# A gated unit whose two gates accumulate on one PSUM bank, in a four-layer graph network

### What does this kernel compute?

```python
h = x
for _ in range(3):
    a_in  = einsum('nm,bmd->bnd', adj, h)
    a_out = einsum('nm,bmd->bnd', adj, h)
    av = concatenate([a_in, a_out], axis=-1)
    z  = sigmoid(lin(av, w3_w, w3_b) + lin(h, u3_w, u3_b))
    r  = sigmoid(lin(av, w4_w, w4_b) + lin(h, u3_w, u3_b))
    hv = tanh(lin(av, w5_w, w5_b) + lin(r * h, u5_w, u5_b))
    h  = (1 - z) * h + z * hv
return h
```

### What was edited?

U3 h stays in GQ. W4 a is accumulated onto it there, ScalarE takes the r tanh straight from the bank, then (W3 - W4) a is accumulated onto the same bank, which then holds U3 h + W3 a, and ScalarE takes the z tanh from it. W34 holds W3 - W4, worked out once at the start. The ScalarE copy of U3 h and both VectorE sums disappear, and their entries leave the order strings; the other entries keep their order. The matmuls of z now wait for the r tanh, those of v (W5 a) no longer wait for the r sum.

```diff
-        W3, W4, W5, U3, U5 = (pair(n, [128, KB, D]) for n in ("w3", "w4", "w5", "u3", "u5"))
+        W34, W4, W5, U3, U5 = (pair(n, [128, KB, D]) for n in ("w34", "w4", "w5", "u3", "u5"))
...
-            def hu_copy(g, n):
-                k_ = n % KB
-                act.wait_ge(hu_mm, step(g, n) + 1)
-                act.activation(hu[:, k_, :, :], feat(GQ)[:, k_, :, :], ACT.Copy).then_inc(hu_copied, 1)
-
             def r_tanh_part(g, n):
                 k_ = n % KB
-                act.wait_ge(r_sum, step(g, n) + 1)
-                act.activation(rt[:, k_, :, :], rt[:, k_, :, :], ACT.Tanh, bias=bias_r[:, k_:k_ + 1], scale=0.5).then_inc(r_tanh, 1)
+                act.wait_ge(r_mm, step(g, n) + 1)
+                act.activation(rt[:, k_, :, :], feat(GQ)[:, k_, :, :], ACT.Tanh, bias=bias_r[:, k_:k_ + 1], scale=0.5).then_inc(r_tanh, 1)
...
             def z_tanh_part(g, n):
                 k_ = n % KB
-                act.wait_ge(z_sum, step(g, n) + 1)
-                act.activation(zt[:, k_, :, :], zt[:, k_, :, :], ACT.Tanh, bias=bias_z[:, k_:k_ + 1], scale=0.5).then_inc(z_tanh, 1)
+                act.wait_ge(z_mm, step(g, n) + 1)
+                act.activation(zt[:, k_, :, :], feat(GQ)[:, k_, :, :], ACT.Tanh, bias=bias_z[:, k_:k_ + 1], scale=0.5).then_inc(z_tanh, 1)
...
+                dve.tensor_tensor(raw_3[0], raw_3[0], raw_4[0], ALU.subtract).then_inc(raw_ready, 1)
...
-            def r_sum_part(g, n):
-                k_ = n % KB
-                dve.wait_ge(r_mm, step(g, n) + 1)
-                dve.wait_ge(hu_copied, step(g, n) + 1)
-                dve.tensor_tensor(rt[:, k_, :, :], feat(GP)[:, k_, :, :], hu[:, k_, :, :], ALU.add).then_inc(r_sum, 1)
-
...
-            def z_sum_part(g, n):
-                k_ = n % KB
-                dve.wait_ge(z_mm, step(g, n) + 1)
-                dve.tensor_tensor(zt[:, k_, :, :], feat(GQ)[:, k_, :, :], hu[:, k_, :, :], ALU.add).then_inc(z_sum, 1)
...
-                features(GQ, o, U3, hhi, hlo).then_inc(hu_mm, 1)
+                features(GQ, o, U3, hhi, hlo, stop=False).then_inc(hu_mm, 1)
 
             def r(g, n):
                 o = n % KB
                 pe.wait_ge(a_lo, step(g, n - o) + KB)
...
-                features(GP, o, W4, ahi, alo).then_inc(r_mm, 1)
+                features(GQ, o, W4, ahi, alo, start=False).then_inc(r_mm, 1)
 
             def z(g, n):
                 o = n % KB
-                pe.wait_ge(hu_copied, step(g, n) + 1)
-                pe.wait_ge(a_lo, step(g, n - o) + KB)
-                features(GQ, o, W3, ahi, alo).then_inc(z_mm, 1)
+                pe.wait_ge(r_tanh, step(g, n) + 1)
+                features(GQ, o, W34, ahi, alo, start=False, shared=True).then_inc(z_mm, 1)
 
             def v5(g, n):
-                pe.wait_ge(r_sum, step(g, n) + 1)
+                pe.wait_ge(a_lo, step(g, n - n % KB) + KB)
                 features(GP, n % KB, W5, ahi, alo, stop=False)
...
                 pe.wait_ge(h_new, step(g, n) + 1)
-                pe.wait_ge(z_sum, step(g, n) + 1)
```

More of the change, by code:

```diff
@@ L51 @@
 SCALAR_ORDER = """
-    c_yhi.0+3 c_yhi.1+3 m_vcopy.1+2 m_qhi.0+2 m_qhi.1+2 g_hucopy.1+1 g_norm+0 m_exp.0+2 g_rtanh.0+1
+    c_yhi.0+3 c_yhi.1+3 m_vcopy.1+2 m_qhi.0+2 m_qhi.1+2 g_norm+0 m_exp.0+2 g_rtanh.0+1
     c_norm0.0+3 m_exp.1+2 g_rtanh.1+1 c_norm0.1+3 g_rhi.0+1 g_rhi.1+1 g_ztanh.0+1 c_x1hi.0+3 c_x1hi.1+3
@@ L55 @@
     c_hcopy.1+3 g_hncopy.0+1 m_ohi.0+2 g_hhi.1+1 m_exp.3+2 g_hncopy.1+1 g_ahi.2+1 c_hcopy.2+3 c_hcopy.3+3
-    m_exp.4+2 g_ahi.3+1 g_hucopy.2+1 m_ptcopy.2+2 m_exp.5+2 m_ptcopy.3+2 g_hucopy.3+1 c_exp+3 g_rtanh.2+1
+    m_exp.4+2 g_ahi.3+1 m_ptcopy.2+2 m_exp.5+2 m_ptcopy.3+2 c_exp+3 g_rtanh.2+1
     m_ohi.1+2 g_rtanh.3+1 g_rhi.2+1 g_rhi.3+1 c_etcopy+3 m_exp.6+2 m_exp.7+2 c_eluexp.0+3 g_ztanh.2+1
@@ L59 @@
     m_ptcopy.7+2 g_hncopy.2+1 m_ohi.3+2 g_ahi.4+1 g_hhi.3+1 g_hncopy.3+1 c_eluexp.1+3 c_norm1.0+3
-    g_ahi.5+1 m_norm0.0+2 g_hucopy.4+1 g_hucopy.5+1 g_rtanh.4+1 m_norm0.1+2 g_rtanh.5+1 g_rhi.4+1
+    g_ahi.5+1 m_norm0.0+2 g_rtanh.4+1 m_norm0.1+2 g_rtanh.5+1 g_rhi.4+1
     c_norm1.1+3 g_rhi.5+1 g_ztanh.4+1 g_vtanh.4+1 g_vtanh.5+1 g_ztanh.5+1 m_ht+2 m_h0hi+2 m_x2hi.0+3
-    m_x2hi.1+3 g_ahi.0+2 m_khi.0+3 m_khi.1+3 g_ahi.1+2 g_hucopy.0+2 m_vcopy.0+3
+    m_x2hi.1+3 g_ahi.0+2 m_khi.0+3 m_khi.1+3 g_ahi.1+2 m_vcopy.0+3
@@ L63 @@
 """
 VECTOR_ORDER = """
-    c_ylo.0+3 c_ylo.1+3 g_stats+0 m_qlo.0+2 m_qlo.1+2 c_x1sum.0+3 c_stats.0+3 m_max.0+2 g_rsum.0+1
-    c_x1sum.1+3 c_stats.1+3 m_max.1+2 g_rsum.1+1 g_zsum.0+1 g_rh.0+1 m_max.2+2 g_rh.1+1 m_prd.0+2
-    m_prd.1+2 g_rlo.0+1 g_rlo.1+1 m_max.3+2 c_x1lo.0+3 g_zsum.1+1 c_x1lo.1+3 g_update.0+1 g_update.1+1
+    c_ylo.0+3 c_ylo.1+3 g_stats+0 m_qlo.0+2 m_qlo.1+2 c_x1sum.0+3 c_stats.0+3 m_max.0+2     c_x1sum.1+3 c_stats.1+3 m_max.1+2 g_rh.0+1 m_max.2+2 g_rh.1+1 m_prd.0+2
+    m_prd.1+2 g_rlo.0+1 g_rlo.1+1 m_max.3+2 c_x1lo.0+3 c_x1lo.1+3 g_update.0+1 g_update.1+1
@@ L68 @@
     m_olo.0+2 g_hlo.0+1 m_prd.2+2 g_hlo.1+1 m_max.4+2 m_max.5+2 g_alo.2+1 m_prd.3+2 g_alo.3+1 c_scores+3
[L69 to L72, removed]
@@ L73 @@
-    g_rsum.5+1 g_rh.4+1 m_stats.2+2 g_rh.5+1 g_rlo.4+1 m_x3sum.1+2 g_rlo.5+1 m_stats.3+2 g_zsum.4+1
-    g_zsum.5+1 m_norm1.0+2 m_norm1.1+2 g_update.4+1 g_update.5+1 m_x2lo.0+3 m_x2lo.1+3 m_h0lo+2 g_res+1
+    m_prd.4+2 m_prd.5+2 c_erd+3 m_olo.1+2 g_rh.2+1 g_rh.3+1 m_max.6+2 g_rlo.2+1
+    m_max.7+2 g_rlo.3+1 c_eluin.0+3 m_prd.6+2 m_prd.7+2 c_eluout.0+3 g_update.2+1     m_olo.2+2 g_hlo.2+1 c_stats.2+3 g_update.3+1 m_olo.3+2 c_eluin.1+3 g_alo.4+1 m_obias.0+2 g_hlo.3+1
+    m_stats.0+2 m_obias.1+2 c_eluout.1+3 g_alo.5+1 m_stats.1+2 c_stats.3+3 m_x3sum.0+2
@@ L75 @@
+    g_rh.4+1 m_stats.2+2 g_rh.5+1 g_rlo.4+1 m_x3sum.1+2 g_rlo.5+1 m_stats.3+2     m_norm1.0+2 m_norm1.1+2 g_update.4+1 g_update.5+1 m_x2lo.0+3 m_x2lo.1+3 m_h0lo+2 g_res+1
     m_klo.0+3 m_klo.1+3 g_alo.0+2 g_alo.1+2
@@ L220, in gnn_stack @@
         a_mm, a_hi, a_lo = sem("a_mm"), sem("a_hi"), sem("a_lo")
-        hu_mm, hu_copied = sem("hu_mm"), sem("hu_copied")
-        r_mm, r_sum, r_tanh, rh_done, rh_hi, rh_lo = (sem(n) for n in ("r_mm", "r_sum", "r_tanh", "rh_done", "rh_hi", "rh_lo"))
-        z_mm, z_sum, z_tanh = sem("z_mm"), sem("z_sum"), sem("z_tanh")
+        hu_mm = sem("hu_mm")
+        r_mm, r_tanh, rh_done, rh_hi, rh_lo = (sem(n) for n in ("r_mm", "r_tanh", "rh_done", "rh_hi", "rh_lo"))
+        z_mm, z_tanh = sem("z_mm"), sem("z_tanh")
         hv_mm, hv_tanh, hv_diff, hv_scaled, h_new = (sem(n) for n in ("hv_mm", "hv_tanh", "hv_diff", "hv_scaled", "h_new"))
@@ L254, in inner, with three @@
             return KB * (T - 1) * g + n
[L256 to L260, removed]
+        def three(pe, dst, lhs, rhs, start, stop, shared=False):
+            pe.matmul(dst, lhs[0], rhs[1], start=start, stop=False, skip_group_check=shared)
+            pe.matmul(dst, lhs[1], rhs[0], start=False, stop=False, skip_group_check=shared)
+            return pe.matmul(dst, lhs[0], rhs[0], start=False, stop=stop, skip_group_check=shared)
         def run(order, parts, prepare={}):
@@ L295, in gnn_stack @@
         WEIGHTS = ((W0, raw_w0), (W1, raw_w1), (WK, raw_k), (WV, raw_v), (WQ, raw_q), (WP, raw_p),
-                   (U3, raw_u3), (W4, raw_4[0]), (W3, raw_3[0]), (W5, raw_5[0]), (U5, raw_u5))
+                   (U3, raw_u3), (W4, raw_4[0]), (W34, raw_3[0]), (W5, raw_5[0]), (U5, raw_u5))
         ATT, GATES = slice(2, 6), slice(6, 11)
@@ L626, in gate_weights @@
             def gate_weights():
-                act.wait_ge(raw_ready, 4)
+                act.wait_ge(raw_ready, 5)
                 split(WEIGHTS[GATES])
@@ L638, in _ @@
                                "m_exp": p_exp, "m_ptcopy": pt_copy, "m_ohi": o_hi_part, "m_norm0": o_norm,
-                               "m_ht": ht0_part, "m_h0hi": h0_hi_part, "g_ahi": a_hi_part, "g_hucopy": hu_copy,
+                               "m_ht": ht0_part, "m_h0hi": h0_hi_part, "g_ahi": a_hi_part,
                                "g_rtanh": r_tanh_part, "g_rhi": rh_hi_part, "g_ztanh": z_tanh_part,
@@ L681, in gate_sums @@
                 dve.wait_ge(ld_gates, 16 * 8)
-                for w in (raw_3, raw_4, raw_5):
+                for w in (raw_4, raw_3, raw_5):
                     dve.tensor_tensor(w[0], w[0], w[1], ALU.add).then_inc(raw_ready, 1)
                 dve.tensor_scalar(raw_u5, raw_u5, 0.5, None, ALU.mult).then_inc(raw_ready, 1)
-                dve.wait_ge(raw_ready, 4)
+                dve.wait_ge(raw_ready, 2)
+                dve.tensor_tensor(raw_3[0], raw_3[0], raw_4[0], ALU.subtract).then_inc(raw_ready, 1)
+                dve.wait_ge(raw_ready, 5)
             def gate_weights():
@@ L910, in _ @@
                                "m_stats": m_stats_part, "m_norm1": x3_norm, "m_h0lo": h0_lo_part, "g_alo": a_lo_part,
-                               "g_rsum": r_sum_part, "g_rh": rh_part, "g_zsum": z_sum_part,
+                               "g_rh": rh_part,
```

(4 more changed lines are left out.)

### Where does the old version spend its time?

One profiled execution on the slowest core, in us unless ns is written; L12 is line 12 of the kernel. 1 busy time (PEld: TensorE's weight loads), 2 busy tenths in 40 slices (PEclk: granted clock), 3 DMA queues, 4 the chain that ended last, 5 costly groups with the idle time before them and its releaser, 6 DMA issues.

```text
span 1555.7 us, 27313 instructions
## 1 busy us (share of the span) xinstructions
PE 1437.7 (92%) x8768; PEld 1198.8 (77%) x8768; DVE 1287.0 (83%) x3824; ACT 1046.7 (67%) x2716; POOL 600.9 (39%) x843
## 2 busy tenths in 40 slices
PE   4675999999999999999999999999999999999985
PEld 4565878788887878888787888888787878877764
DVE  4555898988889898888989888898988889897864
ACT  3453867768595866758586675868677685877643
POOL 2234253533534353353436244243624424452400
PEclk7777999999999999999999999999999999999997
DMA  4101001020110102010010201011020100101000
GB/s 145 30 12 28 15 14 42 1 55 2 29 27 15 42 1 55 1 42 15 16 39 1 55 1 42 15 27 30 1 55 1 41 15 15 29 1 42 1 14 14
DMA packets 41295, 39.90 MB, mean 26 GB/s; under 512 B 3777, under 2 KB 41153, under 8 KB 41153
## 3 DMA queue, kind: packets, MB, share of 16 engines
q1 hardware_dynamic: 41152, 38.16, 9.7%
HBM read 12.98 MB, written 8.39 MB: 14 GB/s over the span
## 4 chain that ended last, share of the span: by engine, by line
PE 55%; DVE 27%; ACT 9%; issue 7%; POOL 1%; DMA 0%; SPq 0%; DVEq 0%; ACTq 0%; POOLq 0%
PE MP L258 6%; PE MP L260 5%; PE MP L259 5%; PE GP L258 4%; PE GP L260 4%; PE GP L259 4%; PE GQ L258 3%; PE GQ L259 3%; PE GQ L260 3%; PE GP L950 3%; DVE x L833 3%; DVE r_lo L867 3%; PE MP L944 2%; PE GQ L1121 2%; PE CP L258 2%
## 5 line engine op out<-in xcount | busy, mean ns | idle before, releaser
L431 POOL TENSOR_TENSOR p<-p,prd 128x512 f32<-128x512 f32 x128 | 163.4, 1291 | 306.3 <-DVE prd L804 306.3
L536 ACT ACTIVATE p<-p,pnm 128x128 f32<-128x128 f32 x512 | 199.2, 395 | 21.3 <-DVE pnm L798 20.3
L258 PE MATMUL GP<-a_lo,w_hi 128*128 128x512 f32 x384 | 156.3, 407 | 0.0
L260 PE MATMUL GP<-a_hi,w_hi 128*128 128x512 f32 x384 | 152.1, 396 | 0.0
L259 PE MATMUL GP<-a_hi,w_lo 128*128 128x512 f32 x384 | 151.8, 395 | 0.0
L380 POOL TENSOR_TENSOR gln_ve<-gln_mv,eps 128x4 f32<-128x4 f32 x16 | 3.2, 202 | 301.2 <-DVE gln_mv L705 301.2
L794 DVE CUSTOM_DVE_ANT_0 p<-MP,mask 128x128 f32<-128x128 f32 x512 | 118.1, 285 | 0.2 <-issue 0.2
L536 ACT ACTIVATION_READ_ACCUMULATOR p<-p,pnm 128x1 f32 x512 | 98.4, 192 | 0.0
L596 ACT ACTIVATE zt<-zt,bias_z 128x512 f32<-128x512 f32 x96 | 68.8, 717 | 43.7 <-DVE zt L872 43.2
L851 DVE TENSOR_TENSOR rt<-GP,hu 128x512 f32<-128x512 f32 x96 | 66.3, 690 | 34.5 <-PE GP L260 32.8
L861 DVE SCALAR_TENSOR_TENSOR rt<-rt,ht 128x512 f32<-128x512 f32 x96 | 89.2, 941 | 0.4 <-ACT rt L586 0.4
(11 more groups left out here) (198 smaller groups left out, 4898.4 us busy)
## 6 DMA issues: line engine op xcount, KB each, us to landing
kd_both<-k_both SPq DMA_DIRECT2D x128, 128.0 KB, 2.6
xin<-in_x SPq DMA_DIRECT2D x16, 512.0 KB, 3.9
out<-hv SPq DMA_DIRECT2D x16, 512.0 KB, 2.9
p<-in_w SPq DMA_DIRECT2D x2, 256.0 KB, 4.6
p<-in_wqkv SPq DMA_DIRECT2D x2, 256.0 KB, 5.8
pt<-in_w SPq DMA_DIRECT2D x2, 256.0 KB, 3.4
hu<-in_w SPq DMA_DIRECT2D x2, 256.0 KB, 4.3
rt<-in_w SPq DMA_DIRECT2D x2, 256.0 KB, 4.8
```

The lines of the kernel that those rows point to most:

```text
L258: pe.matmul(dst, lhs[0], rhs[1], start=start, stop=False)
L260: return pe.matmul(dst, lhs[0], rhs[0], start=False, stop=stop)
L431: pool.tensor_tensor(p, p, prd[b % 2][:, block_heads(k_)].unsqueeze(2).to_broadcast((128, HB, N)), ALU.mult).then_inc(sc_norm, 1)
L536: last = act.activation(p[:, h_, :], p[:, h_, :], ACT.Exp, bias=pnm[b % 2][:, h_:h_ + 1], scale=SCALE, accum_out=pden[b % 2][:, h_:h_ + 1])
```

### What were the times without the change?

| what | value |
|---|---|
| median of 3 runs | 1556.54 us (1550.92 to 1556.84) |
| the profiled execution's own time | 1557.64 us |
| its span in the trace | 1555.7 us |
| TensorE matmul busy | 1437.7 us (92%), 8768 instructions |
| VectorE busy | 1287.0 us (83%), 3824 instructions |
| ScalarE busy | 1046.7 us (67%), 2716 instructions |
| GpSimd busy | 600.9 us (39%), 843 instructions |
| chain that ended last, by engine | TensorE 55%, VectorE 27%, ScalarE 9%, issue 7% |

### What happened to the run time?

New time over old: 1.0047, so close to no change.

The changed kernel took 1561.02 us (median of 7 runs, 1558.86 to 1563.02), the kernel before 1553.14 us in the same comparison (1550.69 to 1556.84). The ratio is 1.0047, interval 1.0030 to 1.0063: slower by about 7.3 us (the two medians lie 7.9 us apart), where a gain of 14 us had been forecast.

A forecast was written before the change was run, and what follows sets the result against it. TensorE was taken to bound the middle; 1556.5 - 14 (x3 wait) - 3 (last batch) - 2 (smaller waits) + 5 (z stall) = about 1542 us, range 1530 to 1553 us.

The forecast's parts named there:

- TensorE bounds the middle and the change can only win back its idle time: Middle stretches: TensorE busy 189.00 of 194 us, leaving about 5 us per stretch to win, some 35 us over seven.
- taking two r sums and two z sums from VectorE brings x3: TensorE's x3 wait: x3 comes about 2.4 us earlier, exceeding the 1.2 us wait; about 14 of 16 us return.
- the z stall costs 0.4 us per iteration at the first half of step 1: z's matmuls wait for the r tanh: about 0.3 us, with restart perhaps 0.4 us, so 5 us over 15 iterations.
- the other halves are free: z's matmuls in the other halves: the tanh moves ahead of z with the sum gone; no cost was added.
- the lone last batch saves 2 to 3 us: Last batch, gated unit running alone: about one sum (0.7 us) saved per step, some 2 to 3 us.
- small waits give 2 us: A few smaller waits, places not named, were to give back 2 us.
- The way to the other side that had been named: ScalarE's queue holds both early tanh behind exponentials; TensorE stalls 1.5 us at z per iteration, near 1561 us; slower: 0.06.

### Why was the prediction wrong?

The main cause of the loss: z's matmuls add onto the bank that the r tanh reads, so they must wait for it, and in step 1 that tanh stands in ScalarE's order behind four attention exponentials. TensorE, which bounds the kernel, stalls there 0.45 us in each steady iteration, 1.8 us in the last but one, and 1.7 us in the last, where the tanh stands behind the normalisation of the previous output. With nothing changed but that tanh put ahead of the exponentials, the steady iteration fell from 90.48 to 90.03 us and the time from 1.0047 to 1.0012 of the kernel before; with only that wait added to the kernel before, its time rose to 1.0031. The stretch at full clock, from the first steady input product to the last transposes of x3, took 1252.4 us before, 1259.0 us after and 1251.7 us with the tanh moved. So the stall accounts for the whole loss of that stretch, and the last batch's 1.7 us, which the moved tanh does not remove, come on top.

- That TensorE bounds the middle and the change can only win back its idle time: right. It was busy 189.00 us in 194 us before and 188.37 us after.
- That taking two r sums and two z sums from VectorE brings x3 (the third layer's normalised output, which TensorE transposes for the gated unit) forward by 2.4 us and returns 14 us: wrong, and the step that decided the sign. TensorE's wait for x3 of up to 1.2 us stayed (16.0 us before, 16.4 us after). The z sums had run while VectorE would otherwise wait for GpSimd's scale for x3; without them it waits 1.0 us for that scale in each iteration. The r sums stood ahead of an r h product that waits for an r tanh, which in ScalarE's order follows a normalisation (0.97 us of waiting in one steady iteration). And the last half of x3 meets GpSimd's bias addition of 2.36 to 2.54 us: one normalising instruction takes 2.4 to 2.5 us beside it and 0.41 us without. With that addition moved away, the distance to x3's transposes from the matmul ahead fell from 1.50 to 0.11 us in the kernel before with all its sums. A queue that runs almost without gaps had been read as a queue whose length sets the end.
- That the z stall costs 0.4 us per iteration at the first half of step 1: right, 0.45 us. That the other halves are free: wrong for step 2, where the tanh stands behind layer 2's exponentials and z is 0.15 us late. 0.26 us come back at the product with r h, which no longer waits. The two longer stalls at the end were not in the forecast either.
- That the lone last batch saves 2 to 3 us: not seen. From the last input product to the end of the span it is 1555.7 - 1304.49 = 251.2 us before and 1557.0 - 1304.67 = 252.3 us after, although the clock granted in the last 56 us was lower before (0.80 against 0.88). The z stall of 1.7 us stands against whatever the sums saved.
- That small waits give 2 us: no. TensorE's wait of the h transposes went from 3.3 to 5.1 us; a wait of 5.1 us for VectorE's `k_both` went, and one for ScalarE's `pt` grew from 0.7 to 6.2 us.
- The way to the other side that had been named, both tanh held behind the exponentials and about 1561 us, is what happened at one of the two. That 1561 us came out is luck: the stalls were smaller than the 1.5 us named, and the gains that the sum set against them did not come.

On pages: the Trainium skill, "SBUF — State Buffer", section "Who interferes with whom", says that VectorE and GpSimd share a port pair, that a `tensor_scalar` in a two-port mode may take it, and that the later of the two then blocks fully. The trace agrees: the normalising instruction ends 0.15 us after the addition, where alone it takes 0.41 us in all. No row of the trace names the mode. By that rule the collision comes from the two running at the same time and not from the length of VectorE's queue, and with the addition moved the instruction took 0.41 us again.

Open: what the start-up costs, and what a saving would be if both the tanh and the addition stood elsewhere. The work on W3 - W4 was not tried alone. Up to the first steady input product the profiled executions took 222.6 us before (granted clock 0.82), 218.6 us after (0.87) and 217.0 us with only the wait added (0.86): one execution each at different clocks, which decides nothing over 1 to 2 us.

### What carries over to other kernels?

Before counting freed time on a helper engine as a gain, take its queue at the point where the bounding engine waits and ask what that last instruction would wait for if the ones ahead were gone: here a scale and an addition on GpSimd, and ScalarE's order. Accumulating two results one after the other on one bank saves copies but makes the bounding engine wait for a reader on another engine, so the reader's place in its queue must be moved in the same change, and the first and last iterations, where other work stands ahead of the reader, must be looked at by themselves. An entry moved in one queue moves what waits for it in others: look at the DMA queue too.

### What did the runs show of the hardware?

A VectorE normalising instruction of 128x256 took 0.40 to 0.42 us alone and 2.40 to 2.47 us when it met GpSimd's addition of 128x1024, in every iteration in which that ran beside it.

ScalarE's tanh of 128x512 took 673 ns on average with its input in PSUM and 715 ns with its input in SBUF.

TensorE can pay for a long wait beyond the wait. In the changed kernel with the addition moved, z waited 2.22 us in the iteration shown; the granted clock was 1.00 in the 6 us ahead and 0.59 in the 3.3 us behind, most of it at the lower level of 1.2 GHz. Timeline and windows of that kernel:

```profile
890.13 0.39 PE L257 MATMUL GQ<-a_hi,w_hi 128*128 128x512 f32 x1
892.74 0.50 PE L255 MATMUL GQ<-a_lo,w_hi 128*128 128x512 f32 x1 [2.22 <-ACT rt L578]
...
894.17 0.63 PE L256 MATMUL GQ<-a_hi,w_lo 128*128 128x512 f32 x1
894.60 0.63 PE L257 MATMUL GQ<-a_hi,w_hi 128*128 128x512 f32 x1
...
896.95 0.40 PE L257 MATMUL GP<-a_hi,w_hi 128*128 128x512 f32 x1
897.19 0.40 PE L255 MATMUL GP<-a_lo,w_hi 128*128 128x512 f32 x1
```

```profile
884.00:890.00 6.00, 6.00 (x33) 5.11 (x33) 3.69 (x17) 1.92 (x4) 6.00 (x3) 1.00 0.37 96
...
892.70:896.00 3.30, 3.26 (x9) 2.59 (x10) 1.01 (x6) 3.30 (x12) 1.02 (x2) 0.59 0.00 0
```

Starts lie 0.43 us apart there (894.17 to 894.60) instead of 0.24 (896.95 to 897.19). Nine of twelve steady iterations lost 1.4 to 1.9 us in this way against the three at full clock, whose wait at z was as long. The stall of 0.45 us in the changed kernel has no such tail.
